# Second stage of a two-level Strassen kernel: weight sums on another engine, loads in another order, last pass with alternating buffers

**Profile.** How to read it: one execution, slowest core, us unless ns; L and a number is a source line. 1 busy time by engine, 2 the same in 40 slices (tenths; PEclk the granted TensorE clock), 3 DMA queues, 4 the chain that set the end, 5 groups by cost and what they waited for, 6 DMA issues and landing times.

```text
span 2254.6 us, 29358 instructions
## 1 busy us (share of the span) xinstructions
PE 2070.1 (92%) x10880; PEld 1753.2 (78%) x10880; DVE 1621.9 (72%) x2337; ACT 886.9 (39%) x1417; POOL 232.0 (10%) x119
## 2 busy tenths in 40 slices
PE   4999999999999999699899989989989989998886
PEld 4788778788877777589889888978977867876665
DVE  8998889769974653655676675676677787768775
ACT  8655555545552332433522422332242242242221
POOL 5000000000000001111011011003001201201111
PEclk8999999999999999799999999989989999999998
DMA  9688888878878887654647756767577776784565
GB/s 290 224 264 242 254 255 264 249 247 270 252 247 251 267 265 257 220 175 172 245 168 268 277 182 218 258 218 255 186 263 235 251 254 203 269 279 160 194 203 195
DMA packets 408773, 532.43 MB, mean 236 GB/s; under 512 B 23184, under 2 KB 293216, under 8 KB 408504
## 3 DMA queue, kind: packets, MB, share of 16 engines
q1 hardware_dynamic: 405320, 519.52, 70.0%
q0 software_dynamic: 3312, 11.03, 1.5%
HBM read 339.61 MB, written 191.91 MB: 236 GB/s over the span
## 4 chain that ended last, share of the span: by engine, by line
PE 67%; DVE 12%; DMA 9%; issue 5%; SPq 3%; POOL 1%; ACT 1%; DVEq 0%; POOLq 0%; ACTq 0%
PE big L1574 16%; PE big L1575 16%; PE big L1576 16%; PE big L1762 7%; PE big L1760 7%; DVE xs L1330 3%; DMA a_br<-a_sel_d 3%; DMA xg<-xc_d 2%; PE big L1589 2%; DMA comb_raw<-wc_d 2%; DVE r_sb L1408 1%; DVE comb L1298 1%; POOL total L883 1%; DMA rq<-xc_d 1%; PE big L1570 1%
## 5 line engine op out<-in xcount | busy, mean ns | idle before, releaser
L1760 PE MATMUL big<-comb,xs 128*128 128x256 f32 x1920 | 493.3, 292 | 63.3 <-DVE r_sb L1408 41.6
L1762 PE MATMUL big<-comb,xs 128*128 128x272 f32 (+1 forms) x1920 | 490.3, 295 | 0.0
L1574 PE MATMUL big<-wq,tile 128*128 128x512 f32 x1088 | 468.8, 431 | 1.9 <-DVE tile L1238 1.8
L1760 PEld LDWEIGHTS big<-comb,xs 128*128 128x128 f32 x1920 | 381.1, 199 | 72.5 <-issue 33.0
L1574 PE MATMUL big<-comb,xs 128*128 128x512 f32 x928 | 379.3, 409 | 60.4 <-DVE r_sb L1408 40.0
L1576 PE MATMUL big<-wq,tile 128*128 128x512 f32 x1088 | 427.4, 393 | 0.0
L1575 PE MATMUL big<-wq,tile 128*128 128x512 f32 x1088 | 426.2, 392 | 0.0
L1762 PEld LDWEIGHTS big<-comb,xs 128*128 128x128 f32 x1920 | 381.3, 199 | 1.5
L1575 PE MATMUL big<-comb,xs 128*128 128x512 f32 x928 | 376.4, 406 | 0.0
L1576 PE MATMUL big<-comb,xs 128*128 128x512 f32 x928 | 374.8, 404 | 0.0
L1408 DVE TENSOR_TENSOR r_sb<-big,r_sb 128x512 f32<-128x512 f32 x328 | 224.7, 686 | 149.7 <-PE big L1576 92.7
(11 more groups left out here) (128 smaller groups left out, 2485.6 us busy)
## 6 DMA issues: line engine op xcount, KB each, us to landing
raw<-in_L_cond_weight_dram SPq DMA_DIRECT2D x128, 512.0 KB, 4.5
xg<-xc_d SPq DMA_DIRECT2D x112, 512.0 KB, 4.8
xc_d<-rq SPq DMA_DIRECT2D x26, 1792.0 KB, 7.7
r_sb<-m_d SPq DMA_DIRECT2D x80, 512.0 KB, 5.9
m_d<-r_sb SPq DMA_DIRECT2D x64, 512.0 KB, 2.9
wi_d<-tb SPq DMA_DIRECT2D x56, 512.0 KB, 5.8
comb_raw<-wi_d SPq DMA_DIRECT2D x56, 512.0 KB, 8.9
tb<-wc_d SPq DMA_DIRECT2D x111, 256.0 KB, 5.6
```

The lines of the kernel that those rows point to most:

```text
L1574: nc.tensor.matmul(out_ap, t_hi, m_hi, start=first, stop=False, skip_group_check=onto)
L1760: nc.tensor.matmul(big[:, bank, 0:HW], x, w[:, 0:HW], start=begin, stop=end, skip_group_check=not opens)
L1762: ins = nc.tensor.matmul(big[:, bank + 1, 0:wide], x, w[:, HW:HW + wide], start=begin, stop=end, skip_group_check=not opens)
```

**Starting point.**

| | before |
|---|---|
| time, median of 3 | 2256.28 us (2249.59 to 2260.77) |
| profiled execution: its time, its span | 2256.43 us, 2254.6 us |
| TensorE busy | 2070.1 us (92%) |
| VectorE busy | 1621.9 us (72%) |
| ScalarE busy | 886.9 us (39%) |
| GpSimd busy | 232.0 us (10%) |
| mean granted TensorE clock | 0.957 |
| DMA | 532.43 MB, mean 236 GB/s |
| chain that ended last, by engine | PE 67%, DVE 12%, DMA 9%, issue 5%, SyncE's queue 3% |

**Task.**

```python
w = NF4[codes].reshape(-1, 64) * absmax[:, None]          # 2048 x 2048
base = einsum('bsi,oi->bso', x, weight) + bias1
low = einsum('bsi,bri->bsr', x, lora_a[adapter_id])       # rank 16
cond = base + scale[:, None, None] * einsum('bsr,bor->bso', low, lora_b[adapter_id])
out = x + einsum('bsd,od->bso', cond, w.reshape(2048, 2048)) + bias2
```

**Patch.**

- The sums of weight blocks go from GpSimd to VectorE: one at a time, at fixed steps of units 2 to 5 of a pass (`SUM_STEPS`). The loads of blocks are issued one per product instead of four together, and their stores are spread in the same way.
- In each unit the load of the next `x` is issued first, ahead of the stores of the last unit, and the LoRA columns are loaded a unit earlier, at the end of the unit before.
- One `x` operand (A22) gets a second buffer, and the high and low halves of the last operands are made one step earlier.
- In the last pass the two `total` buffers change their parts from unit to unit; the result that GpSimd finishes is written into `r_sb` and stored from there.
- At the border of the two stages the blocks have two more buffers, four of the sums are split straight from the block buffer instead of going through DRAM, and the order of loads, sums and splits is new.

```diff
     DIRECT = {A11: (0, 0), A12: (0, 1), S4: (1, 1)}
     BLOCKS = [(0, 0), (1, 0), (1, 1), (0, 1)]
     B11, B12, B22, B21 = range(4)
+    AT_BORDER = [(SS1, 0), (SS1, 1), (S2, 0), (S2, 1), (S3, 1), (A22, 1)]
     KIND_OF = {SS1: B11, S3: B12, S2: B22, A22: B21}
     COPIED = (0, 1, 2, 6)
...
+    SUM_STEPS = {(2 + 2 * c + p, k): (c, n) for c in range(2)
+                 for p, k, n in ((0, 0, B11), (0, 1, B12), (0, 6, B22), (1, 0, B21))}
...
+        xs2 = [xs[A22], at("xs2", 124, [P, 2, QT, P], F32R)]
+
+        def x_slot(u, f):
+            return xs2[u % 2] if f == A22 else xs[f]
+
...
+        tb_late = [at(f"tb_late{i}", 49 + 4 * i, [P, HALF, SW], F32) for i in range(2)]
+
+        def block_at(i, c, n):
+            return tb_late[n] if (i, c) == (0, 1) and n < B22 else tb[n]
+
...
@@ -558,13 +575,15 @@
 
             def load_total(u, m):
                 q = u % QB
-                if u > BOTH:
-                    sp.wait_ge(s_out[m], 32 * (u - BOTH))
-                else:
+                if u == BOTH:
                     for n in range(4):
-                        sp.wait_ge(s_wist[n], 16 * 2 * NF)
+                        sp.wait_ge(s_wist[n], 16 * stored(n, NF, 0))
+                elif m == 0:
+                    sp.wait_ge(s_fin[1], u - BOTH)
+                else:
+                    sp.wait_ge(s_out[0], 32 * (u - BOTH))
                 for t in range(2):
-                    sp.dma_start(total[m][:, t, :, :].rearrange("p n o -> p (n o)"), m_d[2 + m, q, :, t, :]
+                    sp.dma_start(total[(u + m) % 2][:, t, :, :].rearrange("p n o -> p (n o)"), m_d[2 + m, q, :, t, :]
                                  ).then_inc(s_tld[m], 16)
 
             def out_block(q, t, m, h):
...
@@ -590,7 +609,8 @@
             def store_total(u, m):
                 sp.wait_ge(s_fin[m], u - BOTH + 1)
                 for t in range(2):
-                    sp.dma_start(out_block(u % QB, t, m, 1), total[m][:, t, :, :].rearrange("p n (c o) -> p (n c) o", c=2)
+                    src = r_sb[u % 2] if m else total[u % 2]
+                    sp.dma_start(out_block(u % QB, t, m, 1), src[:, t, :, :].rearrange("p n (c o) -> p (n c) o", c=2)
                                  ).then_inc(s_out[m], 16)
 
...
@@ -687,44 +707,36 @@
                         sp.wait_ge(s_wst, 16 * HK * 2)
                         for c in range(2):
                             load_half_comb(0, A11, c)
-                    if s == 9:
+                    if s == 10:
                         sp.wait_ge(s_trq, NS * PIECES)
                         sp.wait_ge(s_btst, 16 * j)
-                        sp.wait_ge(s_wst, 16 * (HK * j + 3))
-                        for n in (B11, B12, B21):
-                            load_block(0, 0, n)
+                        sp.wait_ge(s_wst, 16 * (HK * j + 4))
+                        for n in (B11, B12):
+                            for c in range(2):
+                                load_block(0, c, n)
+                        load_block(0, 0, B21)
                     if s == 14:
                         sp.wait_ge(s_wst, 16 * (HK * j + 6))
                         load_block(0, 0, B22)
-                        store_sum(0, 0, B11)
                     if s == 15:
-                        store_sum(0, 0, B12)
-                        store_sum(0, 0, B22)
-                        store_sum(0, 0, B21)
-                        load_half_comb(0, SS1, 0)
-                        load_block(0, 1, B11)
-                        sp.wait_ge(s_wist[B12], 16)
-                        load_block(0, 1, B12)
-                        sp.wait_ge(s_wist[B22], 16)
-                        sp.wait_ge(s_wst, 16 * (HK * j + 7))
-                        load_last_b22([[(6, 8)], [(6, 7)]])
-                        sp.wait_ge(s_wist[B21], 16)
-                        load_block(0, 1, B21)
                         sp.wait_ge(s_xst, 16 * UNITS)
                         load_x(0)
                         load_a(0)
-                        load_half_comb(0, S2, 0)
+                        store_sum(0, 0, B12)
                     if s == 16:
                         sp.wait_ge(s_evac, g - 1 - j)
                         sp.dma_start(wc_d[j, A11, :, HK - 1, :], cs[:, A11, :]).then_inc(s_wa, 16)
-                        store_sum(0, 1, B11)
                         sp.wait_ge(s_acc, g)
                         load_half_comb(0, S4, 0)
                         load_last_s4([[(6, 8)], [(6, 7)]])
+                        store_sum(0, 0, B21)
+                        sp.wait_ge(s_clo, half_at(0, S2, 0))
+                        load_last_b22([[(6, 8)], [(6, 7)]])
                         sp.wait_ge(s_wa, 16)
                         load_last_b22([[], [(7, 8)]])
                         load_last_s4([[], [(7, 8)]])
-                        load_half_comb(0, SS1, 1)
+                        sp.wait_ge(s_wist[B21], 16)
+                        load_block(0, 1, B21)
                 n, ahead = pieces_of(g), [i + 3 for i in groups_of(g) if i + 3 < 4 * UNITS]
...
                     load_half(g + 2, 1)
-            store_sum(0, 1, B12)
-            store_sum(0, 1, B22)
-            load_half_comb(0, S2, 1)
             sp.wait_ge(s_acc, JOBS)
             load_half_comb(0, S3, 0)
-            load_half_comb(0, S3, 1)
             for c in range(2):
                 load_half_comb(0, A12, c)
-            store_sum(0, 1, B21)
-            sp.wait_ge(s_tcomb, 4 * HK * NS)
-            sp.dma_start(wc_d[NS - 1, A12:, :, HK - 1, :].rearrange("f p o -> p f o"), cs[:, A12:, :]).then_inc(s_wst, 16)
-            for c in range(2):
-                load_half_comb(0, A22, c)
...
                 turn = q == QB - 1 and i < LAST
+                if u + 1 < NU:
+                    sp.wait_ge(s_xlo, NF * (u + 1))
+                    load_x(u + 1)
                 if 1 <= u <= BOTH:
                     store_sums(u - 1, 1)
                 if u > BOTH:
-                    for m in range(2):
-                        store_total(u - 1, m)
-                if u + 1 < NU:
-                    sp.wait_ge(s_xlo, NF * (u + 1))
-                    load_x(u + 1)
-                if u + 1 < LOWS:
-                    load_a(u + 1)
+                    store_total(u - 1, 0)
+                    load_total(u, 0)
+                    store_total(u - 1, 1)
+                    load_total(u, 1)
                 if 2 * QB < u <= LOWS:
                     store_low(2 * (u - 1 - 2 * QB))
                 for k in range(NF):
@@ -776,27 +780,35 @@
                             load_half_comb(i + 1, INNER[k], c)
                     if k == 1 and QB <= u + 1 < BOTH:
                         load_base(u + 1)
-                    if k == 3 and 2 * QB < u <= LOWS:
+                    if k == 5 and 2 * QB < u <= LOWS:
                         store_low(2 * (u - 1 - 2 * QB) + 1)
                     if k == 3 and u + 1 >= LOWS and u + 1 < NU:
                         load_g(u + 1)
-                    if k == 1 and u >= BOTH:
+                    if k == 1 and u + 1 == BOTH:
                         for m in range(2):
-                            load_total(u, m)
-                    if k == 3 and i < LAST:
-                        if q == 1:
-                            if i == 0:
-                                sp.wait_ge(s_wst, 16 * HK * NS)
-                            load_blocks(i + 1, 0)
-                        if q == 3:
-                            for n in range(4):
-                                store_sum(i + 1, 0, n)
-                            load_blocks(i + 1, 1)
-                        if q == 5:
-                            for n in range(4):
-                                store_sum(i + 1, 1, n)
+                            load_total(BOTH, m)
+                    if u == 0 and k == 3:
+                        load_a(1)
+                        sp.wait_ge(s_tcomb, 4 * HK * NS)
+                        sp.dma_start(wc_d[NS - 1, A12:, :, HK - 1, :].rearrange("f p o -> p f o"), cs[:, A12:, :]
+                                     ).then_inc(s_wst, 16)
+                    if i < LAST and q in (2, 4) and k in (2, 3):
+                        store_sum(i + 1, q // 2 - 1, k - 2)
+                    if i < LAST and q in (3, 5) and k in (1, 2):
+                        store_sum(i + 1, q // 2 - 1, k + 1)
+                    if i < LAST and q in (1, 3) and k >= 3:
+                        c, n = q // 2, k - 3
+                        sp.wait_ge(s_prod, NF * u + k)
+                        if u == 1:
+                            sp.wait_ge(s_wst, 16 * HK * NS)
+                            sp.wait_ge(s_clo, 2 * NF)
+                        sp.wait_ge(s_ws, 4 * (2 * (i + 1) + c))
+                        sp.wait_ge(s_wist[n], 16 * stored(n, i + 1, c))
+                        load_block(i + 1, c, n)
                 if u < BOTH:
                     store_sums(u, 0)
+                if u + 2 < LOWS:
+                    load_a(u + 2)
```

(161 more changed lines are left out.)

26 lines of the change are left out of this document (11 added, 15 removed).

**After the run.** The kernel now needs 4.9% less time.

The changed kernel takes 2143.06 us (median of 4 runs, 2139.83 to 2147.89) against 2253.42 us measured beside it (2249.59 to 2260.77): 0.9508 of the time before, 95% interval 0.9475 to 0.9541. The profiled execution took 2144.57 us with a span of 2142.8 us.

A forecast was written before the change was run, and what follows sets the result against it. The prediction took TensorE, which keeps stopping, as the second stage's bound. Middle passes -55 us, last pass -40 and border -12 sum to -107 us, 2149; with new waits 2155 us, in 2105 to 2205.

The forecast's parts named there:

- The middle passes: Middle passes: LoRA columns loaded a unit earlier remove about 30 of 38 us of waits, plus 25 of clock: -55 us.
- The clock lost at the stops: Middle passes: as the waits go, nearly half of the 57 us of lost TensorE clock comes back: 25 us.
- The last pass: Last pass: x loaded first takes GpSimd's addition off the chain; 5 to 6 us less per unit, -40 us.
- The border: Between the stages, 900 to 920 us: TensorE busy 8.03 of 20 us; four sums skip DRAM, -12 us.
- The risk: 48 block sums in VectorE's order, each block 5 us late, hold additions up to 240 us; end about 2270 us.
- new waits: VectorE waiting for paced blocks takes some of the gain back: 2149 us becomes 2155 us.

**Why the prediction was right in its total and wrong in two of its steps.**

The forecast was 2155 us (2105 to 2205), faster; measured were 2143.06 us, a ratio of 0.951 (0.9475 to 0.9541). The main cause, as the runs show it: TensorE stood still in three places, and the change takes away most of these waits. In the passes VectorE, which works in program order, was held by the sums of weight blocks that GpSimd made beside it, and TensorE waited behind VectorE; with these sums put back on GpSimd the kernel took 34.7 us more. At the border of the two stages the first weight operands came late; with the border put back the kernel took 28.6 us more. In the last pass the next `x` was loaded behind stores of finished results; with it loaded first that pass is 36.5 us shorter. (The put-backs need not add up to the gain: they were made one at a time.)

- **The middle passes, forecast at -55 us: the size was near, the cause only in part.** A unit is the work of one batch in one pass (8 to a pass, numbered through from 0 to 55); the two traces differ by 47.9 us in units 2 to 47. The prediction credited all of it to the LoRA columns, loaded a unit earlier, whose load of 9.69 us stood on the chain. In the trace before, that load explains two units, 20 and 28: they took 26.4 and 26.6 us, VectorE idle for 7.6 and 6.5 us until the columns landed, and become 12.7 us shorter together. Seven units in which GpSimd summed weight blocks (4, 10, 12, 18, 26, 34 and 42) become 22.5 us shorter; two of them, 34 and 42 (24.2 and 25.6 us), lie in passes that have no LoRA columns to load. The first units of passes 1 to 5 make up the other 12.8 us. With the LoRA load put back behind `x` the kernel took 7.5 us more, and only in the first unit of three passes (about 3 us in each). With the block sums back on GpSimd it took 34.7 us more; that is more than the 22.5 us of those seven units, as units 18 and 26 now took 26.0 and 25.8 us, before the change 22.0 and 21.6. While GpSimd sums (2.4 to 2.9 us each), a VectorE addition with both inputs in SBUF is held until the sum ends: 2.19 us instead of 0.18 us for 16 columns; an addition from PSUM keeps its 0.68 us. The prediction did name that GpSimd would no longer work beside VectorE, and gave it no price. Not every unit with a sum was slow: units 36 and 44 kept their 20.4 us.
- **The clock lost at the stops: right as a mechanism, but not at each stop.** In units 2 to 47 TensorE's idle time falls by 28.4 us (67.4 to 39.0 us), and it is busy 19.5 us less with as many matmuls, at a mean clock of 0.98 instead of 0.96; 30 us of waits and 25 of clock were forecast. In a unit with a wait of 3.4 us TensorE then ran for 7 us at a clock of 0.54, and the unit became 6.5 us longer. But in unit 34 before the change a wait of 3.6 us left the clock at 1.00 and cost 3.8 us.
- **The last pass, forecast at -40 us by taking GpSimd's addition out of the chain ahead of the `x` load: right, though not unit by unit.** It became 36.5 us shorter, and 3.1 us came back in the tail behind the last products. The forecast took 5 to 6 us from each of eight units; six units fell from 28.2 to 29.7 us to 21.5 to 23.4, 5.7 to 7.2 us each, the first became 2.4 us longer, and the last, at 20.8 us before, had nothing to lose. (The 30 us with 92 matmuls were a window; a unit of this pass has 84.) With the load put behind the stores again the kernel took 2202.84 us, 59.8 us more. With the totals in fixed buffers it took 2141.83 us: the alternating buffers do not carry the gain.
- **The border, forecast at -12 us: the term was mis-sized.** The traces differ by 24.4 us there (8.6 ahead of unit 0, 15.8 in unit 0), and the border put back alone costs 28.6 us. Only the window 900 to 920 had been counted, 12 idle us; TensorE's waits were 9.4, 4.3, 3.6 and 7.8 us, the last of them until 947 us, and the clock stayed at 0.81 and 0.83 in the two windows behind 920. Another 6.2 us in unit 1, for which the forecast had no term, are those of GpSimd's sums for the first pass after: with the border put back and these sums on VectorE, unit 1 keeps its 19.9 us. With only the eight sums of the border on GpSimd the kernel took 9.5 us more, with overlapping intervals, so how much of the border the engine makes stays open.
- **The risk, blocks that land late and stop VectorE for up to 240 us: did not come.** In the middle of pass 1 (unit 10) the sum takes 1.22 us on VectorE and the unit 19.9 us. VectorE takes over 48 additions there and 8 at the border, and its busy time over the whole span fell all the same, from 1621.9 to 1607.4 us: its 392 subtractions that make the low halves of `x` alone fell from 337.7 to 259.2 us, as they are held less.

An over-sized middle (by 7 us), an over-sized last pass (by 7 us with the tail), an under-sized border (by 12 us, by 19 with unit 1) and 6 us allowed for new waits nearly cancel: that the total came out 12 us from the forecast is in part luck.

**What to carry to other kernels.**

Where units of the same work take different times, put the slow ones beside what the other engines do in them before crediting a load that happens to stand on the chain: here the LoRA load was in the chain and cost 7.5 us when put back, and GpSimd's sums, hardly in it, cost 34.7. One row of a chain tells of its own unit: the load's row held for two slow units, and seven others had another cause. Work given to an idle engine is not free if the busy one is held meanwhile, as VectorE was by GpSimd's sums; and in a queue that works in order, what the next unit needs goes ahead of stores that wait for the last one. Price a stop of TensorE at between once and twice its length, as the time at the lower clock can come on top: before the change stops of 3.4 to 3.9 us made units 1, 10, 20, 28, 34 and 42 longer by 3.8 to 6.5 us.

**What was not expected of the hardware.**

- Beside a GpSimd sum of 128x1024 in fp32 a VectorE addition of 128x16 took 2.19 us instead of 0.18 us, and GpSimd's own sum up to 2.86 us instead of 2.40; additions with one input in PSUM stayed at 0.68 us.
- With the block sums back on GpSimd, a wait of 3.4 us was followed by 7 us at a clock of 0.54, though TensorE was busy for 6.72 us of them; before the change a wait of 3.6 us in another unit (34) was followed by no lower clock, 1.00 over that unit.
